# A mask stored in planes, and an earlier place for one group of transposes

## The diff under test

On the host, each row of the mask is laid out as 384 real parts followed by 384 imaginary parts, where they alternated before. The tiles `raw` and `squares` get a dimension for the part, and every reader takes a contiguous plane in place of every second element. In TensorE's program, the turns of the squares' sums move to the start of the step, ahead of the channel-end work and the product sm, in steps 0, 1, 2, 6 and 7 of a channel (not in step 0 of a layer's first channel); in steps 3, 4 and 5 they stay behind the product.

```diff
+def planes(mask):
+
+    v = mask.view(np.float32).reshape(N, C, S, S, 2)
+    return np.ascontiguousarray(np.moveaxis(v, 4, 3)).reshape(N, C, S, 2 * S)
...
-        raw = sb("raw", P, RAW, SCH, 2 * S)
-        squares = sb("squares", P, SCH, 2 * S)
+        raw = sb("raw", P, RAW, SCH, 2, S)
+        squares = sb("squares", P, SCH, 2, S)
...
-                v = squares[:, :, :].rearrange("p m (t r) -> p m t r", r=2)
-                eng.tensor_tensor(qsum[:, j % 2, :, :], v[:, :, :, 0], v[:, :, :, 1], ALU.add).then_inc(qsum_ready, 1)
+                eng.tensor_tensor(qsum[:, j % 2, :, :], squares[:, :, 0, :], squares[:, :, 1, :], ALU.add).then_inc(qsum_ready, 1)
...
-                v = raw[:, j % RAW, :, :].rearrange("p m (t r) -> p m t r", r=2)
+                v = raw[:, j % RAW, :, ri, :]
                 for k in range(SCH):
                     for m, n in ((0, P), (1, REST)):
                         a = at + k * stride + m * P
-                        last = turn(bank[:, a:a + n], v[0:n, m, k * P:(k + 1) * P, ri])
+                        last = turn(bank[:, a:a + n], v[0:n, m, k * P:(k + 1) * P])
...
             def step(base, j, it=None, c=None, fetch=None, last=False):
                 t = base + j
+                early = it is not None and j not in (3, 4, 5)
+                if early and not (c == 0 and j == 0) and t + 4 < TILES:
+                    transpose_squares(t + 4, j + 4)
                 if it is not None:
                     scratch(t, j, it, c, fetch)
                     products_sm(t, j, c % 2)
...
-                if j + 4 >= 0 and t + 4 < TILES:
+                if not early and j + 4 >= 0 and t + 4 < TILES:
                     transpose_squares(t + 4, j + 4)
...
-                v = raw[:, j % RAW, :, :].rearrange("p m (t r) -> p m t r", r=2)
-                eng.scalar_tensor_tensor(En[:, j % 2, 0, :, :], v[:, :, 0:HALF, 0], TINY, WN, ALU.add, ALU.mult)
-                eng.tensor_tensor(En[:, j % 2, 1, :, :], v[:, :, 0:HALF, 1], WN, ALU.mult).then_inc(En_ready, 1)
+                v = raw[:, j % RAW, :, :, 0:HALF]
+                eng.scalar_tensor_tensor(En[:, j % 2, 0, :, :], v[:, :, 0, :], TINY, WN, ALU.add, ALU.mult)
+                eng.tensor_tensor(En[:, j % 2, 1, :, :], v[:, :, 1, :], WN, ALU.mult).then_inc(En_ready, 1)
```

More of the change, by code:

```diff
@@ L345, in load @@
             def load(l, n, j):
-                eng.dma_start(raw[:, j % RAW, :, :],
+                eng.dma_start(raw[:, j % RAW, :, :, :].rearrange("p m r t -> p m (r t)"),
                               masks[l][j, n].rearrange("(m p) f -> p m f", p=P)).then_inc(raw_loaded[j % RAW], 16)
@@ L417, in take_squares @@
                 wait(eng, qsum_ready, t)
-                eng.activation(squares[:, :, :], raw[:, j % RAW, :, :], ACT.Square).then_inc(squares_ready, 1)
+                eng.activation(squares[:, :, :, :], raw[:, j % RAW, :, :, :], ACT.Square).then_inc(squares_ready, 1)
             def log_magnitude(t, j):
@@ L1319 @@
             if k == "knowledge_mask":
-                a = a.view(np.float32)
+                a = planes(a)
             par[k].append(give(f"L{l}_{k}", a))
```

## The program it belongs to

```python
mask = softmax(abs(km), axis=-2) * exp(1j * angle(km))   # km: N x C x 384 x 384, complex64
sig  = fft(x)
corr = mean(irfft((sig[:, :, None] * conj(sig)[:, None])[..., :half]), -1)
sm   = einsum('bics,jcst->bijct', sig, mask)
tm   = einsum('bjct,jcst->bjcs', sig, mask)
ent  = cos(pol) * irfft((sig[:, None] * sm)[..., :half]) \
     + sin(pol) * irfft((sig[:, :, None] * tm[:, None])[..., :half])
mix  = exp(-0.5 * ((corr - mean_i) / std_i) ** 2)[..., None]
y    = sum(mix * ent + (1 - mix) * x[:, :, None], axis=2) / N
```

## The kernel as it stood

| | |
|---|---|
| median of 3 runs | 2539.75 us (2537.77 to 2540.37) |
| profiled execution: time, span | 2522.91 us, 2521.1 us |
| busy: TensorE, its weight loads | 2344.1 us (93%), 2212.8 us (88%) |
| busy: ScalarE, VectorE, GpSimd | 2258.7 us (90%), 2119.0 us (84%), 2106.5 us (84%) |
| DMA | 525.87 MB, 209 GB/s |
| chain that ended last | TensorE 58%, ScalarE 17%, VectorE 9%, issue 9% |

### One profiled run, no edit

One profiled execution on the slowest core, in us unless ns is written; L12 is line 12 of the kernel. 1 busy time (PEld: TensorE's weight loads), 2 busy tenths in 40 slices (PEclk: granted clock), 3 DMA queues, 4 the chain that ended last, 5 costly groups with the idle time before them and its releaser, 6 DMA issues.

```text
span 2521.1 us, 67542 instructions
## 1 busy us (share of the span) xinstructions
PE 2344.1 (93%) x24762; PEld 2212.8 (88%) x24762; DVE 2119.0 (84%) x5567; ACT 2258.7 (90%) x3440; POOL 2106.5 (84%) x1920
## 2 busy tenths in 40 slices
PE   3999999999899999999989999999998999999997
PEld 2898998989889989999988899989988989899896
DVE  5788888888788888888878888888887888888886
ACT  5899999999799999999969999999997999999993
POOL 3789899888588898889858889898985888889984
PEclk9999999999899999999989999999999999999999
DMA  6577676676467667767647667676774667667672
GB/s 219 169 226 215 214 233 217 212 233 208 160 196 227 219 212 231 224 206 234 214 147 219 214 219 218 222 223 207 230 218 151 213 218 228 213 216 228 213 221 53
DMA packets 286161, 525.87 MB, mean 209 GB/s; under 512 B 16777, under 2 KB 150281, under 8 KB 285705
## 3 DMA queue, kind: packets, MB, share of 16 engines
q1 hardware_dynamic: 285832, 521.55, 66.0%
HBM read 486.41 MB, written 35.07 MB: 207 GB/s over the span
## 4 chain that ended last, share of the span: by engine, by line
PE 58%; ACT 17%; DVE 9%; issue 9%; DMA 4%; POOL 2%; SPq 1%; DVEq 0%; ACTq 0%; POOLq 0%
PE IS L729 18%; PE WR L687 11%; PE QT L687 8%; PE IS L687 6%; PE WR L753 6%; ACT squares L418 5%; ACT wT L424 5%; ACT expT L435 4%; DVE expT L1008 4%; PE IS L849 3%; PE IS L878 2%; ACT wT L429 2%; DMA z_rows<-zrow 2%; DMA zspread<-z_rows 2%; PE IS L859 2%
## 5 line engine op out<-in xcount | busy, mean ns | idle before, releaser
L546 POOL TENSOR_TENSOR qsum<-squares 128x1152 f32<-128x1152 f32 x352 | 742.8, 2110 | 99.5 <-ACT squares L418 99.3
L418 ACT ACTIVATE squares<-raw 128x2304 f32<-128x2304 f32 x352 | 743.0, 2111 | 12.1 <-POOL qsum L546 12.1
L552 POOL TENSOR_TENSOR wT<-wT,expT 128x768 f32<-128x768 f32 x352 | 645.4, 1834 | 106.0 <-ACT expT L435 104.9
L435 ACT ACTIVATE expT<-expT,negk 128x384 f32<-128x384 f32 x1056 | 638.8, 609 | 44.7 <-DVE negk L1013 42.3
L1008 DVE CUSTOM_DVE_ANT_0 expT<-QT,wT 128x384 f32<-128x384 f32 x1056 | 529.5, 551 | 106.5 <-ACT wT L429 81.7
L424 ACT ACTIVATE wT<-QT,tiny 128x1152 f32<-128x1152 f32 x352 | 428.5, 1217 | 61.0 <-PE QT L687 58.5
L729 PE MATMUL IS<-En,sig_even 128*128 128x193 f32 x2304 | 424.7, 334 | 27.7 <-DVE prod L1057 26.9
L687 PE MATMUL QT<-cst,qsum 128*128 128x128 f32 x3168 | 412.0, 276 | 23.7 <-POOL qsum L546 17.0
L729 PEld LDWEIGHTS IS<-En,sig_even 128*128 128x128 f32 x2304 | 372.3, 190 | 55.4 <-issue 54.3
L429 ACT ACTIVATE wT<-wT 128x1152 f32<-128x1152 f32 x352 | 410.9, 1167 | 11.1
L687 PEld LDWEIGHTS QT<-cst,qsum 128*128 128x128 f32 x3168 | 361.0, 143 | 30.0 <-issue 17.6
(11 more groups left out here) (161 smaller groups left out, 3151.7 us busy)
## 6 DMA issues: line engine op xcount, KB each, us to landing
raw<-L_knowledge_mask SPq DMA_DIRECT2D x352, 1152.0 KB, 7.2
zspread<-z_rows SPq DMA_DIRECT2D x344, 193.0 KB, 3.4
z_rows<-zrow SPq DMA_DIRECT2D x344, 96.5 KB, 3.1
dft<-dft_table SPq DMA_DIRECT2D x1, 1152.0 KB, 16.4
xall<-x SPq DMA_DIRECT2D x1, 576.0 KB
out<-xall SPq DMA_DIRECT2D x1, 576.0 KB, 4.9
cst<-consts_table SPq DMA_DIRECT2D x1, 516.0 KB
xall<-x SPq DMA_DIRECT2D x1, 480.0 KB
```

Of the source, the lines that this page charges most:

```text
L418: eng.activation(squares[:, :, :], raw[:, j % RAW, :, :], ACT.Square).then_inc(squares_ready, 1)
L435: e = eng.activation(a, a, ACT.Exp, bias=negk[:, j % 4, k:k + 1], accum_out=zsum[:, j % 4, k:k + 1])
L546: eng.tensor_tensor(qsum[:, j % 2, :, :], v[:, :, :, 0], v[:, :, :, 1], ALU.add).then_inc(qsum_ready, 1)
L552: eng.tensor_tensor(w[:, 0:2, :], w[:, 0:2, :], e[:, 0:2, :], ALU.mult)
```

## Measured

Change in run time: +11.2%.

| | before | after |
|---|---|---|
| median | 2538.76 us (2532.0 to 2540.37, 4 runs) | 2821.38 us (2812.61 to 2830.95, 4 runs) |
| span of the profiled execution | 2521.1 us | 2829.2 us |
| VectorE: busy, rest of the span | 2119.0, 402.1 us | 2132.4, 696.8 us |
| ScalarE busy | 2258.7 us (90%) | 2255.3 us (80%) |

The ratio is 1.112, with a 95% interval from 1.1078 to 1.1161: the change costs 283 us. Only GpSimd has much more to do (2106.5 us busy before, 2289.8 after), and it idles longer than before too. VectorE's span outside its busy time grew by 294.7 us, which is nearly the whole growth of the span, 308.1 us; so VectorE's waits are the place to look.

What follows compares the result with a forecast made beforehand. With TensorE, ScalarE and VectorE nearly full, the wait closing a step's loop was taken to bound the kernel. About 200 us lost to the order against 100 us back from the planes gave 2650 us, range 2480 to 2740.

Steps and rivals of the forecast that it cites:

- The mechanism: TensorE's turns wait behind VectorE's third maximum; work that filled the three reductions then comes later, about 4.7 us a channel.
- the sum of the order: Delays at the channel ends from the moved turns: some 4.7 us a channel over 40 channel ends, about 200 us.
- the smears in step 1: TensorE's smears at the channel end, some 2 us, follow the turns; the tail product starts about 2.3 us later.
- the transform in step 2: TensorE's 1.52 us inverse transform moves behind VectorE's maxima, about 1.3 us net a channel.
- the z rows in step 7: TensorE's 2.13 us product comes before the z rows that VectorE copies, about 1.1 us a channel.
- steps 0 and 6: The moved turns in these two steps of a channel were claimed to come out near even.
- the 100 us credited to the planes: TensorE's mask weight loads fall from 205 to 143 ns; 0.3 us a step reaches the end, over 352 steps.
- The rival named in the prediction: TensorE reaches most early steps after the maxima, so nothing waits: about 2440 us; chance of faster 0.24.

## Looking back

### Why the prediction had the direction right and the size wrong

The forecast was slower, 2650 us, between 2480 and 2740. It is slower, but by 283 us (2538.76 to 2821.38), outside the range.

**The main cause is the new order, and in it the channel-end work that waits behind VectorE's maxima.** With the order alone, the mask alternating as before, the kernel took 2839.46 us against 2537.34: 302 us lost. With the turns moved behind the channel-end work, still ahead of the first product, it took 2629.59 us, and VectorE's waits for the smears and the inverse transform went from 111.8 and 111.3 us to almost nothing. So some 210 us of the 302 are the place ahead of the channel-end work; the other 93 us are the place ahead of the first product. Both shares include what a lower clock of TensorE added.

**The mechanism was forecast.** The turns need the banks that the maxima free, and these maxima are VectorE's first long work in a step. TensorE used to fill that time with the smears, the transform or the first product. In the kernel after the change it waits 220.6 us for maxima (6.6 us before) and then does this work while VectorE waits: in a channel of the trace its turns start at 1520.19 us after an idle of 1.43 us, the smears behind them at 1521.44 us, and VectorE waits 2.36 us for these, where 2.3 us had been forecast. With the order alone this wait was 2.8 us on average over 40 channel ends.

**First step that failed: the sum of the order, which was too small and put several steps at nothing.** It gave 2.3 us a channel for the smears in step 1, a net 1.3 us for the transform in step 2 and 1.1 us for the z rows in step 7, held steps 0 and 6 near even, had no term for step 3, and came to about 200 us. The steps of the trace with the order alone, each from the end of VectorE's maxima to the end of the next step's, took in all channels together:

| step | forecast, 40 channel ends | measured, more than before |
|---|---|---|
| 1, smears | 92 us | 120.7 us |
| 2, transform | 52 us | 68.2 us |
| 7, z rows | 44 us | 36.4 us |
| 0 and 6 | near even | 50.5 us |
| 3 | no term | 34.8 us |
| 4 and 5 | no term | 12.5 us |

These are 323 us of the 325 by which this trace is longer than the one before (2846.0 against 2521.1 us); the medians differ by 302. So step 7 was priced about right, and steps 1 and 2, priced from the rows of one channel, some 45 us too low. The larger gap, some 85 us, is in steps 0, 6 and 3. In step 6 the raw mask's turns stand behind the product that now waits for the maxima, and VectorE waited 66.1 us for them where it had not waited before. In step 3, whose order did not change, VectorE waited 42.4 us for the z rows, also none before; that TensorE comes late out of step 2 is likely, but not shown.

VectorE's delay in step 1 also goes on to the other engines: GpSimd's last add of the channel end stands ahead of its sum of squares, and its wait for VectorE rose from 102.3 to 213.6 us; ScalarE's wait for the sum, before its next square, rose from 12.1 to 143.2 us. With the turns behind the channel-end work these are 102.0 and 24.0 us. How much of the loss goes this way was not measured apart.

**Second step that failed: the 100 us credited to the planes.** The mask's weight loads did fall from 205 to 143 ns. But the planes alone, in the old order, took 2613.58 us against 2537.34: 76 us more, not 100 less. The forecast looked at TensorE alone and took no price for the other readers. GpSimd's sum, which reads two planes in place of every second element, went from 2110 to 2652 ns. The loss came out in one step: the steps 3 of this trace took 85.0 us more, the other seven together 3 us. There VectorE's small operation for the group means took 100.7 us in place of 30.9, and each time ended just after an instruction of GpSimd, as if held until then. With the planes and the old order, but squares that alternate again for GpSimd, the group means took 41.4 us and the kernel 2539.15 us. Under the new order the planes show little either way: 2821.38 us with them, 2839.46 without, intervals of the ratio 1.1078 to 1.1161 and 1.1116 to 1.1243.

**What the shorter loads are worth alone stays open.** Both kernels that kept the planes of the mask and gave GpSimd its alternating squares back paid on ScalarE: 2539.15 us with the square at 2370 ns in place of 2111, 2616.69 us with it at 2653 ns. The 77.5 us between them are not ScalarE's alone, since 41.3 us of them lie in the step of the group means, which took 88.6 us in place of 41.4 though the sum took 2108 ns in both: where GpSimd stands when VectorE comes to it counts, and not only how long its sum takes. No kernel had short loads, the fast sum and the fast square at once.

**The rival named in the prediction**, that TensorE reaches most early steps after the maxima, is not what the trace shows: the turns waited for the maxima 143 times, 2 times before.

### What to carry to other kernels

Before work is moved forward in an in-order engine's program, look at what releases it: if that release comes later than the work it jumps over could start, the engine idles, and everything behind it that another engine needs comes late by its own length. Price every step that the work passes through, also those that look even and the one after: here three steps that had been put at nothing cost some 85 us. Price a new layout at every engine that reads it: the turns gained 62 ns or more in each of a tile's twelve loads, while the sum lost some 540 ns in a tile. And where an operation of fixed size has a changing duration, look at what ends just before it does: busy time can hide a wait.

### What the runs showed of the hardware that was not expected

VectorE's TENSOR_SCALAR of 128 x 32 f32 took 0.18 to 3.60 us in the eight traces of this case. In 319 of its 320 executions it ended 0.03 to 0.06 us after an instruction of GpSimd ended. It seems to be held until then, and this wait stands in its duration (773 ns on average before, 2518 ns with the planes alone) and not in the waits of the profile. By what it is held no run shows.

GpSimd's sum of two f32 operands was faster when each read every second element (2110 ns for 1152 elements, real and imaginary part side by side) than when each read a contiguous plane (2644 and 2652 ns). The Trainium skill, page "GPSIMD Engine Reference", section "Performance pitfalls for Q7 kernels", gives a higher price only to steps of over 8 bytes; by that rule the step of 8 bytes is free, which agrees with these rows, but it does not foresee that contiguous reads are slower.

ScalarE's square of 2304 elements took 2113 ns with both sides contiguous, 2400 and 2370 ns with the output across the planes (a step of 8 bytes in the writes) and 2653 ns with the input across (1536 bytes between neighbours).

TensorE's weight load of a 128 x 128 f32 block took 205 ns with a step of 8 bytes and 143 ns contiguous. The Trainium skill, page "SBUF — State Buffer", section "Door 1: The DMA port swizzle", in its note on cachelines, puts what can be strided for free at 4 fp32; the step here is two fp32, and for this reader the rows do not agree.

The mean granted clock of TensorE fell from 0.987 to 0.952 after the change, and to 0.950 with the order alone. In one stretch the windows view has 0.54, near the lower of its two levels (1.2 and 2.4 GHz); TensorE idled 1.46 us around its start, until 1499.71 us. The columns are length, busy time (and count) of each engine, granted clock, DMA share, GB/s:

```profile
1493.00:1499.00 6.00, 4.39 (x37) 3.74 (x35) 5.22 (x16) 5.97 (x10) 5.57 (x5) 1.00 0.86 281
1499.00:1502.00 3.00, 2.29 (x11) 2.32 (x12) 2.96 (x10) 3.00 (x6) 3.00 (x5) 0.54 0.22 56
1502.00:1505.00 3.00, 3.00 (x23) 2.99 (x22) 0.89 (x3) 2.97 (x6) 3.00 (x2) 0.89 0.93 275
```

The timeline of the same stretch shows the twelve matmuls of a product at 2.63 us, where the product at the higher clock takes 2.13:

```profile
1499.71 2.15 PE L692 MATMUL QT<-cst,qsum 128*128 128x128 f32 x9 [1.46 <-DVE kmax L1016]
...
1501.65 2.63 PE L734 MATMUL IS<-En,sig_even 128*128 128x193 f32 x12
```

Another idle of 1.43 us, before the turns at 1520.19 us, left the clock at 1.00 from 1520 to 1530 us. So the kernels with more waits also lost some clock, in part of the steps. With the order alone the matmuls of the products with sm took 801.8 us in place of 772.9, 29 us more for the same work; how much of this reached the end no run took apart.
